# A graph attention kernel in float32 by split products: run-in reordered, the first unit's contraction by halves of W2, rows and passes of the last unit moved, the negated maximum by a reduction

## The chip, the cores and the metric

The kernel runs on one core of a Trainium2 chip. The metric is the device time of one execution in microseconds (us), lower is better; three executions are compared by their median.

## What is computed

`x` is 32 x 256 x 256, `adj` 32 x 256 x 256. Two stages stand one behind the other, each on a layer norm with relu of its input, each added back to it:

```python
h = maximum(layernorm(x), 0)
x = x + L0(h, adj)          # 3 layers: attention with masked softmax, layernorm, W1/gelu/W2, layernorm
h = maximum(layernorm(x), 0)
x = x + L1(h, adj)          # Wh = h W; e = leaky(e_src + e_dst), masked; softmax;
                            # weights under the 16th largest of a row become 0; elu(att @ Wh)
```

A layer of L0 is `attn = softmax(mask(leaky(si + sj + b)))`, `h = layernorm(x + attn @ x)`, `x = layernorm(h + gelu(h W1 + b1) W2 + b2)`, with W1 256 x 1024 and W2 1024 x 256.

## The kernel before

Two graphs of 256 nodes make a group, so there are 16 groups of 512 rows (TILES = 4 tiles of 128). L0 works through 48 units, unit t being group t % 16 in layer t // 16. L1 has 16 final steps, one per group. The whole state stays in SBUF.

Every product is made of three matmuls (`split_product`, L982 to L984): both operands are split in a rounded high part and a low rest, and hi x hi, hi x lo and lo x hi are added up. The high parts are written by ScalarE, the low parts by VectorE.

Each engine has its program written out by hand, and semaphores join them. In a unit TensorE issues `expand` (W1, 8 blocks f into z_ps), in between the transposed probabilities and the aggregation of unit t + 1, then `contract` (W2, 8 blocks for each of the 4 tiles c into y_ps), with `scores` of unit t + 2 and `transpose_h` of unit t + 1 between tiles 1 and 2. ScalarE does gelu and high parts, VectorE low parts (`feed_low`, L1413), residuals, statistics and logits, GpSimd (POOL) scale and shift rows.

The first unit of each layer (t = 0, 16, 32) takes new weights: `split_weights` makes W2's low parts on VectorE (L1443) in two chunks of 4 blocks, chunk 2 behind `feed_low` 3 and chunk 3 behind `feed_low` 6; `w_split` counts them. `contract(t, 0)` waits for chunk 3 in front of block 4.

The run-in is what stands ahead of unit 0: `enter(g)` is a group's statistics on VectorE (L1271, L1275) and its normalisation on ScalarE (L697), `target_scores` and `source_scores` are row products (L1313), `bias_terms(l)` are matmuls of one column each (L1064, 32 records a layer), and `keep_busy(n)` are n matmuls without use (L1072, 128x512, two records each).

In the final steps k = 0 to 15, VectorE runs in step k `result(k - 1)`, `final_logits(k + 1)`, `final_invert(k)`, `h_low` and `select(k + 1)`. `select` takes the eight largest of each row (L1647), negates the first (L1650, into neg_max, which ScalarE's `exps` wait for), replaces them (L1655), writes the row parts for the next group (`rows_low`, L1615), takes the next eight (L1663) and keeps the weights (L1672, counted by `kept_done`). `select(0)` stands ahead of step 0. GpSimd runs in step k, behind `kept_done` k + 1, a mask (L640) and two adds (L646, L650), and in steps 2, 3 and 4 ahead of them also the scale (L568), the shift (L573) and the input (L615) of the last unit's rows, whose statistics VectorE takes in step 4.

Of the kernel before, what the change touches and what calls it, by code (L numbers as in the profile page):

```python
# [5 lines left out]
def gnn_adjacency_kernel(nc, x, adj, vectors, attn_b, w1, b1, w2, w_out, a_out, diagonals, out):  # L6
# [55 lines left out]
    with ctx:  # L62
# [426 lines left out]
        def _(pool):  # L489
# [76 lines left out]
            def scale_rows(l, t):  # L566
                wait_alone(pool, norm2_done, t + 1)
                nc.gpsimd.tensor_tensor(unit_state(t), unit_state(t), row(l, "gamma2"), ALU.mult  # L568
                                        ).then_inc(gamma2_done, 1)

            def shift_rows(l, t):
                wait_alone(pool, gamma2_done, t + 1)
                nc.gpsimd.tensor_tensor(unit_state(t), unit_state(t), row(l, "beta2"), ALU.add  # L573
                                        ).then_inc(x_ready, 1)
# [36 lines left out]
            def add_input(d):  # L611

                wait_alone(pool, xin_loaded, DMA * (d + 1))
                wait_alone(pool, x_ready, t0 + d + 1)
                nc.gpsimd.tensor_tensor(unit_state(d), unit_state(d),  # L615
                                        w_raw[:, bass.ds(d % 2, 1), :].rearrange(
                                            "p s (c d) -> p (s c) d", c=TILES),
                                        ALU.add).then_inc(x1_done, 1)
# [66 lines left out]
            final_steps(pool, final_step, 6)  # L685
# [3 lines left out]
        def _(act):  # L689
# [123 lines left out]
            enter(1)  # L813
# [3 lines left out]
            transposed_hi(0)  # L817
            split_weights(0, (1,))
# [159 lines left out]
        def _(pe):  # L978
# [61 lines left out]
            def contract(t, c, w2=None):  # L1040
                at = slice(c * P, (c + 1) * P)
                for f in range(FB):
                    if w2 is not None and f == FB // 2:
                        pe.wait_ge(w_split, CHUNKS * (w2 + 1))
# [3 lines left out]
                    ins = split_product(y_ps[:, c, :], pairs, f == 0, f == FB - 1)  # L1048
                if c % 2:
                    ins.then_inc(y_done, 1)  # L1050

# [24 lines left out]
            def step(t, gathers=True, attends=True, w2=None, w1_next=None):  # L1076
# [15 lines left out]
                contract(t, 2)  # L1092
                contract(t, 3)
# [4 lines left out]
            keep_busy(6)  # L1098
# [6 lines left out]
            keep_busy(1)  # L1105
            pe.wait_ge(res1_done, 1)
            scores(1)
            bias_terms(1)
            bias_terms(2, 0, FB // 2)
            transpose_h((norm1_done, 1))  # L1110
            bias_terms(2, FB // 2, FB)
# [124 lines left out]
        def _(dve):  # L1236
# [63 lines left out]
            def adj_in_h_bias(g):  # L1300
                return h_bias[:, g % 2, :, :].bitcast(I32)
# [191 lines left out]
            def complete(t, gathers=True, l_after=None, l_weights=None, attend_0=False,  # L1493
# [29 lines left out]
                residual2(t, 0)  # L1523
# [9 lines left out]
                if targets:  # L1533
                    attention_columns()
                residual2(t, 1)
# [5 lines left out]
            enter(1)  # L1541
# [5 lines left out]
            least(0)  # L1547
            attended_low(0)
            enter_mask(1, adj_in_h_bias(1))
            dve.wait_ge(const_loaded, 2 * DMA)  # L1550
            nc.vector.tensor_copy(neg_diag[:, :], h[:, 0, 0:P]).then_inc(diag_set, 1)
            target_scores(0, 1, True)
            transposed_low(0)
            invert(0)
            source_scores(0, 1)
            split_weights(0, (0,))
# [4 lines left out]
            enter(2)  # L1561
            logits(1, True, second=True)
            least(1)
            split_weights(0, (1,))
            h_low(0)
            add_bias_terms()
            attended_low(1)
# [75 lines left out]
            def top_eight(d, p):  # L1643

                wait_alone(dve, leaky_done, d + 1)
                for c in range(TILES):
# [3 lines left out]
                nc.vector.tensor_scalar(neg_max[:, :], top8[:, :, 0], -1.0, None, ALU.mult  # L1650
                                        ).then_inc(max_done, 1)
# [41 lines left out]
            def select(d, p, follows=True):  # L1693
                top_eight(d, p)
                replace_top(d, p)
                if follows:
                    rows_low(d + 1)
                keep_top(d)
                keep(d, p)
# [4 lines left out]
            def final_step(k, p):  # L1704
# [13 lines left out]
                if isinstance(k, int) and k == 4:  # L1718
                    final_moments(GROUPS - 1)

            final_steps(dve, final_step, 6)
# [42 lines left out]
```

## Time and profile before

| | us |
|---|---|
| median of 3 runs | 1578.06 |
| lowest, highest | 1575.54, 1580.77 |
| the profiled execution | 1580.63 |
| its span, first to last instruction | 1578.8 |
| mean granted clock of TensorE over it | 0.99 |

All times in the rows are microseconds from the start of the span, of that one profiled execution. Clock is the granted share of 2.4 GHz: 0.50 is 1.2 GHz.

### The profile page before, as it was taken

The page shows a single profiled execution, that of the slowest core. Times are in us where ns is not written, and L with a number is a line of the kernel's source. Part 1 is how long each engine was busy: PE and PEld are TensorE (multiplying, and loading weights), DVE is VectorE, ACT ScalarE, POOL GpSimd, SP SyncE. Part 2 cuts the span into 40 slices and gives each one's busy share as a digit, 9 for nine tenths or more (in the row PEclk, how much of TensorE's full clock was granted, in tenths as well). Part 3 has the DMA queues.
Part 4 walks back from the last instruction along what each step waited for, and adds up shares of the span by engine and source line. Part 5 has one row for each costly group of instructions (what it writes and reads, how often), then busy time and mean ns, then how long its engine had stood idle before and what let it go on. Part 6 is the DMA issues. An engine that isn't in the chain of part 4 may idle for free. (4 is left out here: it accounts for less than half of the span.)

```text
span 1578.8 us, 34466 instructions
## 1 busy us (share of the span) xinstructions
PE 1539.1 (97%) x10250; PEld 1409.4 (89%) x10266; DVE 1358.7 (86%) x4028; ACT 1219.9 (77%) x2414; POOL 874.2 (55%) x724
## 2 busy tenths in 40 slices
PE   7999999999999999999999999999999999988997
PEld 5999999999998999999999988999999999977886
DVE  7799999999889787887878788888888887799997
ACT  5787888888877777777777787777777777678997
POOL 2364655556454554545555454666666666757673
PEclk8899999999999999999999999999999999999999
DMA  7201111020101000000000101100101010212322
GB/s 273 94 34 64 36 34 66 33 66 7 48 8 34 14 7 13 7 10 10 7 13 7 40 28 48 39 21 20 40 20 40 20 40 14 67 54 80 96 77 67
DMA packets 55057, 66.94 MB, mean 42 GB/s; under 512 B 2656, under 2 KB 47200, under 8 KB 54880
## 3 DMA queue, kind: packets, MB, share of 16 engines
q1 hardware_dynamic: 55008, 66.35, 13.1%
q8 instruction: 23, 0.38, 0.1%
q14 instruction: 26, 0.21, 0.0%
HBM read 53.76 MB, written 12.58 MB: 42 GB/s over the span
## 5 line engine op out<-in xcount | busy, mean ns | idle before, releaser
L982 PE MATMUL y_ps<-w_hi,gt_hi 128*128 128x256 f32 x1536 | 439.1, 286 | 6.2 <-DVE w_lo L1443 6.2
L983 PE MATMUL y_ps<-w_lo,gt_hi 128*128 128x256 f32 x1536 | 434.9, 283 | 0.0
L984 PE MATMUL y_ps<-w_hi,gt_lo 128*128 128x256 f32 x1536 | 434.9, 283 | 0.0
L764 ACT ACTIVATE z_ps<-z_ps,b_col 128x512 f32<-128x512 f32 x384 | 254.3, 662 | 148.7 <-PE z_ps L984 133.4
L1413 DVE TENSOR_TENSOR gt_lo<-z_ps,gt_hi 128x512 fp32r<-128x512 f32 x384 | 262.3, 683 | 54.5 <-ACT gt_hi L767 52.8
L982 PE MATMUL z_ps<-ht_hi,w_hi 128*128 128x512 f32 x768 | 305.2, 397 | 0.4 <-DVE ht_lo L1407 0.3
L982 PEld LDWEIGHTS y_ps<-w_hi,gt_hi 128*128 128x128 f32 x1536 | 294.9, 192 | 8.7 <-DVE w_lo L1443 6.8
L983 PE MATMUL z_ps<-ht_lo,w_hi 128*128 128x512 f32 x768 | 300.9, 392 | 0.0
L984 PE MATMUL z_ps<-ht_hi,w_lo 128*128 128x512 f32 x768 | 299.8, 390 | 0.0
L546 POOL TENSOR_TENSOR h_bias<-h,vec 128x1024 f32 (+1 forms) x48 | 116.2, 2421 | 330.5 <-DVE neg_max L1370 278.0
L983 PEld LDWEIGHTS y_ps<-w_lo,gt_hi 128*128 128x128 f32 x1536 | 295.0, 192 | 1.9
L984 PEld LDWEIGHTS y_ps<-w_hi,gt_lo 128*128 128x128 f32 x1536 | 294.8, 192 | 0.0
L767 ACT ACTIVATE gt_hi<-z_ps 128x512 fp32r<-128x512 f32 x384 | 229.8, 598 | 12.1
L568 POOL TENSOR_TENSOR state<-state,vec 128x1024 f32 (+1 forms) x48 | 115.7, 2411 | 128.4 <-DVE state L1262 122.7
L984 PEld LDWEIGHTS z_ps<-ht_hi,w_lo 128*128 128x128 f32 x768 | 144.6, 188 | 31.0
L982 PEld LDWEIGHTS z_ps<-ht_hi,w_hi 128*128 128x128 f32 x768 | 145.2, 189 | 26.7 <-DVE ht_lo L1407 0.8
L983 PEld LDWEIGHTS z_ps<-ht_lo,w_hi 128*128 128x128 f32 x768 | 145.2, 189 | 24.9
L1313 DVE SCALAR_TENSOR_TENSOR g_raw<-state,vec 128x256 bf16<-128x256 f32 (+1 forms) x384 | 150.3, 438 | 0.0
L756 ACT ACTIVATE h<-h,shift,rstd 128x256 f32<-128x256 f32 x192 | 99.9, 591 | 55.7 <-POOL shift L536 55.7
L551 POOL TENSOR_TENSOR h_bias<-h_bias,vec 128x1024 f32 (+2 forms) x48 | 115.0, 2395 | 33.0 <-DVE neg_max L1370 24.7
L573 POOL TENSOR_TENSOR state<-state,vec 128x1024 f32 (+1 forms) x48 | 117.1, 2439 | 10.3 <-POOL state L568 6.4
L731 ACT ACTIVATE prob<-prob,neg_max 128x256 f32<-128x256 f32 x192 | 95.4, 499 | 35.2 <-DVE neg_max L1370 35.2
(155 smaller groups left out, 3404.4 us busy)
## 6 DMA issues: line engine op xcount, KB each, us to landing
h_bias<-in_adj SPq DMA_DIRECT2D x18, 512.0 KB, 4.1
state<-in_x SPq DMA_DIRECT2D x16, 512.0 KB, 3.6
mask<-mask_store SPq DMA_DIRECT2D x32, 256.0 KB, 2.7
w_raw<-in_x SPq DMA_DIRECT2D x16, 512.0 KB, 3.5
out_x<-state SPq DMA_DIRECT2D x15, 512.0 KB, 3.2
w_raw<-in_adj SPq DMA_DIRECT2D x13, 512.0 KB, 4.7
w_raw<-in_w SPq DMA_DIRECT2D x10, 512.0 KB, 4.4
mask_store<-mask SPq DMA_DIRECT2D x16, 256.0 KB, 4.7
```

Of the source, the lines that this page charges most:

```text
L546: nc.gpsimd.tensor_tensor(hb, h[:, :, :], row(l, "gamma1"), ALU.mult).then_inc(gamma1_done, 1)
L551: nc.gpsimd.tensor_tensor(hb, hb, row(l, "b2"), ALU.add).then_inc(h_bias_done, 1)
L568: nc.gpsimd.tensor_tensor(unit_state(t), unit_state(t), row(l, "gamma2"), ALU.mult).then_inc(gamma2_done, 1)
L573: nc.gpsimd.tensor_tensor(unit_state(t), unit_state(t), row(l, "beta2"), ALU.add).then_inc(x_ready, 1)
L756: ins = nc.scalar.activation(h[:, c, :], h[:, c, :], ACT.Identity, scale=rstd[:, c:c + 1], bias=shift1[:, c:c + 1])
L764: nc.scalar.activation(z_ps[:, f % RING, :], z_ps[:, f % RING, :], ACT.Gelu, bias=b1_col[:, bass.ds(l * FB + f, 1)]).then_inc(g_done, 1)
L767: nc.scalar.activation(gt_hi[:, f, :], z_ps[:, f % RING, :], ACT.Copy).then_inc(g_hi_done, 1)
L982: nc.tensor.matmul(out_ap, l_hi, r_hi, start=(first and n == 0), stop=False)
L983: nc.tensor.matmul(out_ap, l_hi, r_lo, start=False, stop=False)
L984: ins = nc.tensor.matmul(out_ap, l_lo, r_hi, start=False, stop=(last and n == len(pairs) - 1))
L1313: ins = nc.vector.scalar_tensor_tensor(products[:, c, s, :], rows(c), 1.0, w, ALU.mult, ALU.mult, accum_out=src_dst[:, s, c:c + 1])
L1413: nc.vector.tensor_tensor(gt_lo[:, f, :], z_ps[:, f % RING, :], gt_hi[:, f, :].bitcast(F32), ALU.subtract).then_inc(g_split, 1)
```

## The change

- Run-in: VectorE's `enter(1)` goes behind `least(0)`, `enter(2)` behind `add_bias_terms`, and the products and weight splits between them change places; ScalarE's `enter(1)` goes behind `transposed_hi(0)`; TensorE starts with three idle matmuls instead of six, takes `bias_terms(1)` straight behind `aggregate(0)`, `bias_terms(2)` in one piece ahead of `transpose_h`, and two idle matmuls behind it.
- First unit of a layer: `contract` runs blocks 0 to 3 for all four tiles, then (behind `scores` and `transpose_h`) blocks 4 to 7 for all four. The wait for W2's second chunk stands ahead of the second half. VectorE's `residual2(t, 0)` moves from ahead of the logits to the end of the unit, since `y_done` now comes late for both.
- Final stage: ScalarE's `rows_hi(1)` goes ahead of `exps(48)`, and in `select(0)` VectorE's `rows_low(1)` goes ahead of the replacing. GpSimd's three passes over the last unit's rows are cut in halves of two tiles, one half in each of the steps 1 to 6, behind the step's mask and adds. The statistics of the last group go from step 4 to step 7. `neg_max` comes from a reduction over all eight values with `negate` in place of a multiplication of the first by -1.

```diff
-                if at == 2:
-                    scale_rows(last, UNITS - 1)
-                if at == 3:
-                    shift_rows(last, UNITS - 1)
-                if at == 4:
-                    add_input(GROUPS - 1)
...
                 if at != 0:
                     add_result(k - 1)
-                if at == 5:
+                tiles = (0, TILES // 2) if p else (TILES // 2, TILES)
+                if at in (1, 2):
+                    scale_rows(last, UNITS - 1, *tiles)
+                if at in (3, 4):
+                    shift_rows(last, UNITS - 1, *tiles)
+                if at in (5, 6):
+                    add_input(GROUPS - 1, *tiles)
+                if at == 8:
                     relu_root(2 * GROUPS - 1)
...
+            rows_hi(1)
             act.wait_ge(x1_done, GROUPS - 1)
             exps(UNITS, fprob[0], weight, 1.0)
-            rows_hi(1)
...
+            def contract_half(t, w2, half):
+
+                pe.wait_ge(w_split, CHUNKS * w2 + 3 + half)
+                for c in range(TILES):
+                    contract(t, c, half * FB // 2, (half + 1) * FB // 2)
...
                 if w2 is not None:
-                    pe.wait_ge(w_split, CHUNKS * w2 + 3)
-                contract(t, 0, w2)
-                contract(t, 1)
+                    contract_half(t, w2, 0)
+                else:
+                    contract(t, 0)
+                    contract(t, 1)
...
-                residual2(t, 0)
+                if w2 is None:
+                    residual2(t, 0)
...
-                nc.vector.tensor_scalar(neg_max[:, :], top8[:, :, 0], -1.0, None, ALU.mult
-                                        ).then_inc(max_done, 1)
+                nc.vector.reduce_max(neg_max[:, :], top8[:, :, :], AX.X, negate=True
+                                     ).then_inc(max_done, 1)
...
                 top_eight(d, p)
+                if isinstance(d, int) and d == 0:
+                    rows_low(d + 1)
                 replace_top(d, p)
...
-                if isinstance(k, int) and k == 4:
+                if isinstance(k, int) and k == 7:
                     final_moments(GROUPS - 1)
```

TensorE's run-in, from the first instruction to unit 0, before; between the two pieces stands the aggregation of unit 0:

```order
L1072 MATMUL y_ps<-ident 128x512 x6
L994 MATMUL s_ps<-ident,src_dst 128x128 x4
L1064 MATMUL y_ps<-b_col,w_raw 128x1 x16
L1072 MATMUL y_ps<-ident 128x512
L1005 MATMUL s_ps<-ident,prob 128x128 x8
...
L1072 MATMUL y_ps<-ident 128x512
L994 MATMUL s_ps<-ident,src_dst 128x128 x4
L1064 MATMUL y_ps<-b_col,state 128x1 x24
L1026 MATMUL z_ps<-ident,h 128x128 x8
L1064 MATMUL y_ps<-b_col,state 128x1 x8
```

And now:

```order
L1086 MATMUL y_ps<-ident 128x512 x3
L1002 MATMUL s_ps<-ident,src_dst 128x128 x4
L1078 MATMUL y_ps<-b_col,w_raw 128x1 x16
L1086 MATMUL y_ps<-ident 128x512
L1013 MATMUL s_ps<-ident,prob 128x128 x8
...
L1078 MATMUL y_ps<-b_col,state 128x1 x16
L1002 MATMUL s_ps<-ident,src_dst 128x128 x4
L1078 MATMUL y_ps<-b_col,state 128x1 x16
L1034 MATMUL z_ps<-ident,h 128x128 x8
L1086 MATMUL y_ps<-ident 128x512 x2
```

Three idle matmuls fewer stand ahead of the scores, one layer's bias terms stand ahead of the second scores, and real columns in place of bias terms stand right ahead of unit 0.

GpSimd's final steps 2 and 3, before:

```order
L568 TENSOR_TENSOR state<-state,vec 128x1024
L640 TENSOR_SCALAR mask<-h_bias 128x1024
L646 TENSOR_TENSOR state<-state,vec 128x1024
L650 TENSOR_TENSOR state<-state,vec 128x1024
L573 TENSOR_TENSOR state<-state,vec 128x1024
L640 TENSOR_SCALAR mask<-h_bias 128x1024
L646 TENSOR_TENSOR state<-state,vec 128x1024
L650 TENSOR_TENSOR state<-state,vec 128x1024
```

And now (L647 is the mask, L653 and L657 the adds, L569 and L576 half a scale and half a shift):

```order
L647 TENSOR_SCALAR mask<-h_bias 128x1024
L653 TENSOR_TENSOR state<-state,vec 128x1024
L657 TENSOR_TENSOR state<-state,vec 128x1024
L569 TENSOR_TENSOR state<-state,vec 128x512
L647 TENSOR_SCALAR mask<-h_bias 128x1024
L653 TENSOR_TENSOR state<-state,vec 128x1024
L657 TENSOR_TENSOR state<-state,vec 128x1024
L576 TENSOR_TENSOR state<-state,vec 128x512
```

The pass over the last unit's rows is half as long and stands behind the adds, no longer ahead of the mask.

VectorE's `select` of step 1, before:

```order
L1647 MAX top_lists<-prob 128x8 x4
L1650 TENSOR_SCALAR neg_max<-top_lists 128x4
L1655 MATCH_REPLACE g_raw<-top_lists,prob 128x256 x4
L1615 TENSOR_TENSOR w_hi<-z_ps,w_hi 64x512
L1663 MAX top_lists<-g_raw 128x8 x4
```

And now:

```order
L1667 MAX top_lists<-prob 128x8 x4
L1670 TENSOR_REDUCE neg_max<-top_lists 128x4
L1675 MATCH_REPLACE g_raw<-top_lists,prob 128x256 x4
L1635 TENSOR_TENSOR w_hi<-z_ps,w_hi 64x512
L1683 MAX top_lists<-g_raw 128x8 x4
```

One instruction takes another's place; the order is the same.

## Rows read from the trace of the kernel before

**Rows 1.** Part 1 of the page: busy time and share of each engine.
```profile
PE 1539.1 (97%) x10250; PEld 1409.4 (89%) x10266; DVE 1358.7 (86%) x4028; ACT 1219.9 (77%) x2414; POOL 874.2 (55%) x724
```

**Rows 2.** Waits: engine, tile and line, releaser, total, times, longest.
```profile
PE y_ps L982 <- DVE w_lo L1443: 6.2, 3, 2.9
```

**Rows 3.** Windows, run-in: stretch, length, busy PE PEld DVE ACT POOL, clock, DMA.
```profile
20.00:26.00 6.00, 4.50 (x13) 2.65 (x13) 5.21 (x19) 3.94 (x10) 0.73 (x1) 0.50 1.04 370
...
34.00:50.00 16.00, 16.00 (x69) 15.12 (x69) 8.98 (x25) 8.49 (x20) 10.36 (x11) 0.50 0.21 71
50.00:62.00 12.00, 12.00 (x65) 10.35 (x64) 9.30 (x22) 9.70 (x17) 1.04 (x1) 0.98 0.32 106
```

**Rows 4.** Timeline of TensorE in the run-in: start, duration, line, operation.
```profile
6.74 8.42 PE L1072 MATMUL y_ps<-ident 128*128 128x512 f32 x12 [6.74 <-DMA ident<-in_diagonals]
15.43 3.63 PE L1064 MATMUL y_ps<-b_col,w_raw 128*128 128x1 f32 x32
21.48 1.97 PE L1005 MATMUL s_ps<-ident,prob 128*128 128x128 f32 x8 [1.20 <-ACT prob L731]
...
41.38 3.41 PE L1064 MATMUL y_ps<-b_col,state 128*128 128x1 f32 x16
44.66 0.77 PE L982 MATMUL z_ps<-ht_hi,w_hi 128*128 128x512 f32 x1
```

**Rows 5.** Timeline of VectorE in the run-in.
```profile
9.74 1.40 DVE L1271 BATCH_NORM_STATS2 relu_stats<-state 128x6 f32<-128x256 f32 x4
...
15.70 0.69 DVE L1360 SCALAR_TENSOR_TENSOR prob<-s_ps,mask 128x512 f32<-128x512 f32 x1 [1.07 <-PE s_ps L994]
```

**Rows 6.** Timeline of TensorE, contraction of units 16 and 32.
```profile
503.34 0.28 PE L982 MATMUL y_ps<-w_hi,gt_hi 128*128 128x256 f32 x1
...
507.74 0.58 PE L982 MATMUL y_ps<-w_hi,gt_hi 128*128 128x256 f32 x1 [2.81 <-DVE w_lo L1443]
...
520.70 0.40 PE L982 MATMUL z_ps<-ht_hi,w_hi 128*128 128x512 f32 x1
...
953.11 0.39 PE L982 MATMUL y_ps<-w_hi,gt_hi 128*128 128x256 f32 x1 [2.94 <-DVE w_lo L1443]
```

**Rows 7.** Windows, behind the wait of unit 16, columns as in rows 3.
```profile
508.00:511.20 3.20, 3.20 (x16) 3.20 (x17) 3.16 (x17) 2.96 (x5) 0.19 (x1) 0.51 0.00 0
```

**Rows 8.** Timeline of ScalarE, unit 16: the rows that transpose_h waits for.
```profile
508.22 2.08 ACT L756 ACTIVATE h<-h,shift,rstd 128x256 f32<-128x256 f32 x4 [3.39 <-POOL shift L536]
```

**Rows 9.** Windows of line L1650 alone: stretch, length, DVE busy, clock, DMA.
```profile
1400.00:1460.00 60.00, 8.99 (x5) 1.00 0.23 70
...
sum 209.00, DVE 13.04; mean DVE 3.26
```

**Rows 10.** Timeline of VectorE and GpSimd, final steps 2 and 9.
```profile
1417.65 2.37 POOL L646 TENSOR_TENSOR state<-state,vec 128x1024 f32<-128x1024 f32 x1
1417.84 2.20 DVE L1650 TENSOR_SCALAR neg_max<-top_lists 128x4 f32<-128x4 f32 x1
...
1504.89 0.17 DVE L1650 TENSOR_SCALAR neg_max<-top_lists 128x4 f32<-128x4 f32 x1
...
1510.97 2.77 POOL L640 TENSOR_SCALAR mask<-h_bias 128x1024 bf16<-128x1024 int32 x1 [3.41 <-DVE w_raw L1672]
```

**Rows 11.** Windows, one final step without the stall, columns as in rows 3.
```profile
1503.00:1514.10 11.10, 11.05 (x71) 9.85 (x71) 10.86 (x31) 10.92 (x28) 7.48 (x4) 1.00 0.30 94
```

**Rows 12.** Timeline of VectorE: MAX8 of a final step, and rows_low(1).
```profile
1382.56 0.69 DVE L1615 TENSOR_TENSOR w_hi<-z_ps,w_hi 64x512 fp32r<-64x512 f32 x1 [1.11 <-ACT w_hi L853]
...
1503.38 1.40 DVE L1647 MAX8 top_lists<-prob 128x8 f32<-128x256 f32 x4
```

**Rows 13.** Timeline of VectorE and GpSimd, W2's chunk 2 in unit 16.
```profile
497.60 2.40 POOL L568 TENSOR_TENSOR state<-state,vec 128x1024 f32<-128x1024 f32 x1 [3.68 <-DVE state L1262]
497.97 3.11 DVE L1443 TENSOR_TENSOR w_lo<-w_raw,w_hi 128x1024 fp32r<-128x1024 f32 x1
506.47 1.22 DVE L1443 TENSOR_TENSOR w_lo<-w_raw,w_hi 128x1024 fp32r<-128x1024 f32 x1
```

More of the change, by code:

```diff
@@ L609, in _, with add_input @@
             last, t0 = LAYERS - 1, (LAYERS - 1) * GROUPS
-            def add_input(d):
+            def add_input(d, c0=0, c1=TILES):
                 wait_alone(pool, xin_loaded, DMA * (d + 1))
                 wait_alone(pool, x_ready, t0 + d + 1)
[L615 to L618, printed above, removed]
+                part = unit_state(d)[:, c0:c1, :]
+                ins = nc.gpsimd.tensor_tensor(part, part,
+                                              w_raw[:, bass.ds(d % 2, 1), :].rearrange(
+                                                  "p s (c d) -> p (s c) d", c=TILES)[:, c0:c1, :],
+                                              ALU.add)
+                if c1 == TILES:
+                    ins.then_inc(x1_done, 1)
             def last_step(d):
@@ L812, in _ @@
             attend(0)
-            enter(1)
             edge_scores(0)
@@ L817, in _ @@
             transposed_hi(0)
+            enter(1)
             split_weights(0, (1,))
@@ L1038, in expand, with contract @@
                                for k in range(KB)]).then_inc(z_done, 1)
[L1040 to L1044, printed above, removed]
+            def contract(t, c, f0=0, f1=FB):
+                at, whole = slice(c * P, (c + 1) * P), f1 - f0 == FB
+                for f in range(f0, f1):
                     if c == 0:
@@ L1047, in contract @@
                     pairs = [(gt_hi[:, f, at], gt_lo[:, f, at], w2_hi[:, f, :], w2_lo[:, f, :])]
-                    ins = split_product(y_ps[:, c, :], pairs, f == 0, f == FB - 1)
-                if c % 2:
+                    begins = f == 0 and (whole or c % 2 == 0)
+                    ends = f == FB - 1 and (whole or c % 2 == 1)
+                    ins = split_product(y_ps[:, c, :], pairs, begins, ends)
+                if c % 2 and f1 == FB:
                     ins.then_inc(y_done, 1)
+            def contract_half(t, w2, half):
+                pe.wait_ge(w_split, CHUNKS * w2 + 3 + half)
+                for c in range(TILES):
+                    contract(t, c, half * FB // 2, (half + 1) * FB // 2)
             def bias_terms(l, f0=0, f1=FB):
@@ L1091, in step @@
                     transpose_h((norm1_done, t + 2))
-                contract(t, 2)
-                contract(t, 3)
+                if w2 is not None:
+                    contract_half(t, w2, 1)
+                else:
+                    contract(t, 2)
+                    contract(t, 3)
                 if w1_next is not None:
@@ L1097, in _ @@
             pe.wait_ge(ident_loaded, DMA)
-            keep_busy(6)
+            keep_busy(3)
             scores(0)
@@ L1534, in complete @@
                     attention_columns()
+                if w2 is not None:
+                    residual2(t, 0)
                 residual2(t, 1)
@@ L1560, in _ @@
             combine_stats(norm1_index(0))
-            enter(2)
+            source_scores(0, 1)
+            split_weights(0, (1,))
             logits(1, True, second=True)
             least(1)
-            split_weights(0, (1,))
             h_low(0)
             add_bias_terms()
+            enter(2)
             attended_low(1)
@@ L1694, in select @@
                 top_eight(d, p)
+                if isinstance(d, int) and d == 0:
+                    rows_low(d + 1)
                 replace_top(d, p)
-                if follows:
+                if follows and not (isinstance(d, int) and d == 0):
                     rows_low(d + 1)
```

38 lines of the change are left out of this document (20 added, 18 removed).

## The prediction

> **What bounds the kernel.** I read the page's busy times first. TensorE is busy 97% of the span [rows 1], so a change counts where TensorE waits, where its clock is down, or where another engine paces it. The list of waits, taken for TensorE, shows where it waits: 6.2 us for W2's low part, in three places [rows 2]. The windows of the run-in show the clock: granted 0.50 from 20 to 26 us and through all of 34 to 50 us [rows 3]. The timeline of the final steps shows the pace. A step without a stall lasts 11.1 us, with TensorE busy 11.05 and VectorE 10.86 of it [rows 11]; neither has room, so what VectorE loses there is lost by the kernel. The edits thus fall on four places that follow each other, and their gains add up.
>
> **1. The negated maximum: -10.3.** L1650 reads four numbers per partition. It takes 0.17 us at 1504.89, but 2.20 at 1417.84, and there it ends at 1420.04, with GpSimd's add of 1417.65 (ends 1420.02) [rows 10]. It does not compute in that time; it waits for GpSimd. Over all 16 calls it takes 13.04 us, of which 8.99 are in the five calls between 1400 and 1460 [rows 9]; 16 x 0.17 is 2.7, so 10.3 us are stall, on the engine that paces the steps. The trace before holds no tensor reduction. Two things remove the stall. GpSimd's extra pass no longer stands ahead of mask and adds, so in steps 2 to 4, which have a full pass, the adds end as in the other steps, and 3 x 2.03 = 6.1 of the 10.3 would go with L1650 as it was. The other 4.2 go only if the reduction doesn't wait. The maxima over 128x256 elements, which GpSimd also works beside, take 1.40 for four all the same (at 1503.38) [rows 12], so reading alone is no reason to wait.
>
> The Trainium skill ("SBUF — State Buffer", Who interferes with whom) says that `tensor_scalar` can take the port pair that VectorE shares with GpSimd, and that `tensor_reduce` on trn2 never does. L1650's stall agrees with the first half; no run here shows the second. By the rule all 10.3 us go; without it, 6.1.
>
> The reduction reads 32 numbers instead of 4. Its cost lies between that of L1650 (0.17) and of one maximum of 256 elements (1.40 / 4 = 0.35): +0 to +0.18 a step, and I take +0.03, since 32 is much nearer to 4; 16 x 0.03 = 0.5 us.
>
> **2. rows_low(1) sooner: -1.0.** In `select(0)` VectorE waits 1.11 us for ScalarE's `rows_hi(1)` [rows 12], which was queued behind `exps(48)`. Moved ahead on both engines, it is there in time. I take 1.0, for VectorE paces what follows; the bounds are 0 and 1.1.
>
> **3. The half passes: +0.5.** In a step without a stall GpSimd is idle for 3.41 us ahead of the mask at 1510.97, so from 1507.56 [rows 10]. A half pass is half of 2.40 [rows 13], 1.2 us, and ends at about 1508.9. The keep pass, four instructions of 0.4 us that end at 1510.5, starts at 1508.8 and reads both inputs from SBUF. That such a pass waits for GpSimd, rows 13 show: L1443 takes 1.22 us alone, and 3.11 when it is started 0.37 us into a GpSimd pass (that pass ends at 500.00, and 1.1 us later L1443 too). So five of the six steps with a half pass may lose about 0.1 us. Bounds: 0, and 6 x 1.2 = 7.2 if a whole half pass stood in the way.
>
> Final statistics moved from step 4 to 7 cost VectorE the same 1.8 us there: 0. `rows_hi(1)` delays ScalarE's `exps(48)` by nothing, since that waited for the maximum. Sum for the final stage: -10.3 + 0.5 - 1.0 + 0.5 = **-10.3**.
>
> **4. The first unit of a layer: -6.6.** In unit 16 TensorE starts `contract` at 503.34, does 12 matmuls, waits 2.81, and starts unit 17 at 520.70 [rows 6]: 17.36 us. The wait comes with a second price: behind it the clock is down, 16 matmuls take 3.2 us (0.20 each) in the window 508 to 511.2 at a clock of 0.51 [rows 7], where the first 12 took 0.12 each; 16 x 0.08 = 1.3. The chunk is ready at 507.7. Now 48 matmuls come first, 503.34 + 48 x 0.119 = 509.05, and the wait is gone. But now `scores` and `transpose_h` come sooner, and they get a wait of their own: ScalarE's rows for `transpose_h` are done at 508.22 + 2.08 = 510.30 [rows 8]; transposes until 511.15, the second 48 until 516.85. That is 3.85 sooner than 520.70. ScalarE and VectorE follow: edges and `least` come off the same earlier scores, and `ht_lo` is due at some 516.5, just in time. In unit 32 the wait was 2.94 [rows 6] with no drop of the clock; less the new wait of about 0.7 it gives -2.3. In unit 0 the rest of the 6.2 is 0.45, and there `transpose_h`'s rows are ready. Sum -3.85 - 2.3 - 0.45 = -6.6. `residual2(t, 0)` at the end costs VectorE 0.7 us where it last waited for TensorE anyhow: 0. Bounds: -3 (the new waits grow to the 2.8 of the old) and -8.
>
> **5. The run-in: -3.0, between -0.6 and -5.** Ahead of unit 0's logits VectorE drops `enter(1)`, 1.40 [rows 5] and about 0.4 for its second part, and TensorE drops half of its 12 records of 8.42 us, which ran at half clock: three matmuls are 6 x 0.86 = 5.1 us and end at 11.9 instead of 15.2 [rows 4]. VectorE had waited 1.07 for TensorE [rows 5]; all in all the maximum, and `exps(0)` with it, comes 2.3 us sooner. Whether this reaches the end depends on `bias_terms(0)`, which TensorE runs between: its data were there at 15.43 at the latest, I take 15.0, so they don't move. 32 records take 3.63 us at full clock (0.113 each), and at half clock 16 took 3.41 (0.213 each) [rows 4], so 32 take 6.8. Before, the clock was down by 20 us, behind these one-column records [rows 3]. Now TensorE has done nothing but them since 12.6, so I expect the fall in the middle of them: 10 at full, 22 at half, 15.0 + 1.1 + 4.7 = 20.8, plus an idle matmul of 1.7: the transposes at 22.5, where they stood at 21.48 [rows 4]. A loss of 1.0, of which 0.5 is won back in an aggregation wholly at full clock. Then 32 bias records at full (3.6), scores (0.5), 32 at half (6.8) and eight transposes (1.7) end at 42.0, against 41.38. Here lies the gain: unit 0 used to be preceded by 16 more bias records, started at 44.66 and ran at half clock up to 50.3, losing 2.9 us; two idle matmuls with real columns stand there now, and the clock should be back at about 43.5, so that unit 0 starts at 44.5 at full clock: -0.2 - 2.9 = -3.0. Bounds: all of `bias_terms(0)` at half clock and the clock back only at 47, -0.6; all at full clock, -5. GpSimd's `relu_root(2)` and the bias rows behind it end some 9 us later, at about 54, where VectorE wants them at 54; that is the cover, and it is thin.
>
> **Sum.** -10.3 - 6.6 - 3.0 = -19.9. Against the profiled execution's own 1580.63 this gives 1560.7. Its median is 2.6 us lower; of that I count 1.3 as the fall of the clock in unit 16, which need not happen in every execution and which goes anyway, and 1 us as what the other executions had less in general. Predicted: **1560**.
>
> **Rivals.**
> - The reduction waits for GpSimd as L1650 did. For it: same engine, same memory, same moment. Against it: the eight maxima beside it don't wait. 4.2 of the 10.3 stay: 1564. Chance 0.10.
> - The keep pass is held up for a half pass, or ScalarE or GpSimd becomes the bound of the final steps. For it: 10.92 of 11.1 us of ScalarE are busy [rows 11]. Against it: what is removed is a wait, and nothing is added to ScalarE. Up to 6.7 more than counted: 1567. Chance 0.10.
> - The run-in gives nothing or loses, by bias terms at half clock that push everything behind them: 1563 to 1565. For it: TensorE has less real work before 20 us than it had. Chance 0.15.
> - Slower than before: with three idle matmuls and longer stretches of one-column records, TensorE does not get its full clock for a long time. Each microsecond at half clock loses 0.5; it decides from 40 us of it more than now. The place is units 0 and 1. Against it: dense matmuls of unit 0 brought the clock back within 6 us [rows 3, 4]. Above 1580. Chance 0.02.
> - The halves move the wait of units 16 and 32 instead of removing it, and the reorder of the final stage doesn't help: no gain that can be told, 0.05.
>
> The forecast has the remaining 0.58. About 0.3%, 4.7 us, is what a measurement of this kernel tells from no change; all rivals but the last two lie beyond it: faster 0.93, same 0.05, slower 0.02. The range takes in both bounds of the run-in, and the first three rivals: 1554 to 1569.
>
> **What the new profile would show.** The reduction's 16 calls sum to 3 to 4 us instead of 13; the steps from 2 on are 11.1 to 11.3 us apart, but step 7 about 13. TensorE's waits for w_lo are gone, and there are small ones for ScalarE's rows h or scores in units 16 and 32; the unit's `contract` to next `expand` is 13.5 us. The clock is full from about 43.5. I am wrong if a new wait of over 1 us appears in a final step, if the clock is still at half beyond 47 us, or if unit 0's VectorE waits for `h_bias`.

## The result and the profile after

| | before | changed |
|---|---|---|
| median, us | 1579.41 (4 runs, 1575.54 to 1584.01) | 1563.50 (4 runs, 1562.22 to 1565.18) |
| profiled execution, us | 1580.63 | 1562.77 |
| its span, us | 1578.8 | 1561.0 |

The ratio is 0.9896, 95% interval 0.9876 to 0.9916. A second set of five runs gave 1564.0 and 0.9905 (0.9888 to 0.9921). The medians are 15.9 us apart, the two profiled executions 17.9; the stretches below are those of the profiled ones.

Three fixed places divide the two traces: TensorE's first `expand` matmul of a unit (tile z_ps from ht_hi), and in the final stage the 16 instructions that write neg_max. The first forecast adds the run-in's 3.0 and unit 0's 0.45.

| stretch | forecast | measured |
|---|---|---|
| to the start of unit 2 | -3.45 | 103.17 to 101.84: -1.33 |
| unit 16 | -3.85 | 32.17 to 28.50: -3.67 |
| units 32 and 33 | -2.3 | 58.31 to 56.53: -1.78 |
| first to last neg_max | -10.3 | 181.03 to 169.90: -11.13 |
| sum | -19.9 | -17.9 |

Line numbers shift: L982 is now L990, L994 L1002, L1005 L1013, L1026 L1034, L1064 L1078, L1072 L1086, L1650 L1670, L1672 L1692, L568 L569, L640 L647, L1407 L1424, L1313 L1330, L1615 L1635, L756 L764. TensorE's waits (tile and line, releaser, total, times, longest), against [rows 2]:

```profile
...
PE z_ps L990 <- DVE ht_lo L1424: 4.4, 3, 2.9
PE y_ps L1078 <- DMA h<-in_diagonals: 2.6, 1, 2.6
...
PE s_ps L1002 <- DVE g_raw L1330: 1.2, 3, 0.6
...
PE z_ps L1034 <- ACT h L764: 0.6, 2, 0.3
```

The 6.2 us for w_lo are gone. The longest wait for ht_lo, 2.9, is in the first final step (at 1383.27), where TensorE waited 1.7 before (at 1390.77). A wait of 2.6 for the diagonals is new, in the run-in. TensorE's timeline there (start, duration), against [rows 4]:

```profile
15.46 6.99 PE L1078 MATMUL y_ps<-b_col,w_raw 128*128 128x1 f32 x32 [2.61 <-DMA h<-in_diagonals]
...
31.21 3.63 PE L1078 MATMUL y_ps<-b_col,state 128*128 128x1 f32 x32
...
35.17 6.73 PE L1078 MATMUL y_ps<-b_col,state 128*128 128x1 f32 x32
43.50 2.88 PE L1086 MATMUL y_ps<-ident 128*128 128x512 f32 x4
45.82 0.79 PE L990 MATMUL z_ps<-ht_hi,w_hi 128*128 128x512 f32 x1
```

And windows of it (stretch, length, busy PE PEld DVE ACT POOL, granted clock, DMA), against [rows 3]:

```profile
16.00:22.00 6.00, 6.00 (x30) 6.00 (x29) 5.16 (x18) 2.72 (x9) 2.67 (x3) 0.50 1.06 395
...
28.00:34.00 6.00, 5.93 (x50) 5.93 (x50) 5.37 (x21) 5.02 (x7) 0.00 (x0) 0.96 0.63 223
...
36.00:44.00 8.00, 8.00 (x37) 7.84 (x38) 4.68 (x16) 3.90 (x9) 2.17 (x3) 0.50 0.09 23
...
46.00:50.00 4.00, 4.00 (x22) 3.21 (x21) 3.79 (x12) 3.94 (x10) 2.08 (x3) 1.00 0.71 216
```

All of `bias_terms(0)` now runs at 1.2 GHz: the clock fell at 14.8, while TensorE stood in the wait for the diagonals. Unit 0 runs at 2.4 GHz, where 34 to 50 us were at 0.50 before. Unit 16 on TensorE, against [rows 6, 7]; the window behind it shows the clock at 1.00:

```profile
502.05 0.28 PE L990 MATMUL y_ps<-w_hi,gt_hi 128*128 128x256 f32 x1
...
508.14 0.62 PE L1002 MATMUL s_ps<-ident,src_dst 128*128 128x128 f32 x4 [0.18 <-DVE g_raw L1330]
509.03 1.09 PE L1034 MATMUL z_ps<-ident,h 128*128 128x128 f32 x8 [0.27 <-ACT h L764]
...
515.71 0.40 PE L990 MATMUL z_ps<-ht_hi,w_hi 128*128 128x512 f32 x1
```

```profile
503.00:516.00 13.00, 12.55 (x104) 12.09 (x103) 12.29 (x42) 8.69 (x21) 3.47 (x6) 1.00 0.07 21
```

Final step 3 on GpSimd and VectorE, against [rows 9, 10]:

```profile
1408.54 2.37 POOL L657 TENSOR_TENSOR state<-state,vec 128x1024 f32<-128x1024 f32 x1 [0.20 <-POOL state L653]
1410.86 1.29 POOL L569 TENSOR_TENSOR state<-state,vec 128x512 f32<-128x512 f32 x1
1414.34 2.77 POOL L647 TENSOR_SCALAR mask<-h_bias 128x1024 bf16<-128x1024 int32 x1 [2.19 <-DVE w_raw L1692]
```

```profile
1408.42 0.19 DVE L1670 TENSOR_REDUCE neg_max<-top_lists 128x4 f32<-128x32 f32 x1
...
1412.39 1.67 DVE L1692 SCALAR_TENSOR_TENSOR w_raw<-vec,top_lists,w_raw 128x256 f32<-128x256 f32 x4
```

The reduction takes 0.19 us, and the group of its 16 calls (busy in all, mean ns) 3.0 instead of 13.04:

```profile
L1670 DVE TENSOR_REDUCE neg_max<-top_lists 128x4 f32<-128x32 f32 x16 | 3.0, 187 | 1.7
```

### The profile page after: what moved, and what is told of

It reads as the page before. It is cut to its first block and busy times, and to the rows that moved or that the text cites. A ratio compares the mean times of both kernels' runs of the same rounds, so it can differ in the third digit from the quotient of the medians.

```text
span 1561.0 us, 34426 instructions
## 1 busy us (share of the span) xinstructions
PE 1537.2 (98%) x10262; PEld 1408.3 (90%) x10262; DVE 1348.6 (86%) x4028; ACT 1219.2 (78%) x2414; POOL 879.8 (56%) x727
## 5 line engine op out<-in xcount | busy, mean ns | idle before, releaser
L990 PE MATMUL y_ps<-w_hi,gt_hi 128*128 128x256 f32 x1536 | 438.0, 285 | 0.0
L990 PE MATMUL z_ps<-ht_hi,w_hi 128*128 128x512 f32 x768 | 304.9, 397 | 0.5 <-DVE ht_lo L1424 0.3
L990 PEld LDWEIGHTS y_ps<-w_hi,gt_hi 128*128 128x128 f32 x1536 | 294.2, 192 | 1.9
L569 POOL TENSOR_TENSOR state<-state,vec 128x1024 f32 (+2 forms) x49 | 115.9, 2365 | 121.4 <-DVE state L1279 121.4
L990 PEld LDWEIGHTS z_ps<-ht_hi,w_hi 128*128 128x128 f32 x768 | 144.7, 188 | 27.2 <-DVE ht_lo L1424 1.3
L1330 DVE SCALAR_TENSOR_TENSOR g_raw<-state,vec 128x256 bf16<-128x256 f32 (+1 forms) x384 | 150.6, 439 | 1.2 <-ACT state L705 1.2
L764 ACT ACTIVATE h<-h,shift,rstd 128x256 f32<-128x256 f32 x192 | 100.0, 591 | 56.0 <-POOL shift L536 56.0
```

The source lines that it names most:

```text
L569: ins = nc.gpsimd.tensor_tensor(part, part, row(l, "gamma2", c1 - c0), ALU.mult)
L764: ins = nc.scalar.activation(h[:, c, :], h[:, c, :], ACT.Identity, scale=rstd[:, c:c + 1], bias=shift1[:, c:c + 1])
L990: nc.tensor.matmul(out_ap, l_hi, r_hi, start=(first and n == 0), stop=False)
L1330: ins = nc.vector.scalar_tensor_tensor(products[:, c, s, :], rows(c), 1.0, w, ALU.mult, ALU.mult, accum_out=src_dst[:, s, c:c + 1])
```

## The experiments

Twelve runs, the last of them the changed kernel once more. The comparison is with the kernel before on the same chip; "units 0+1" is from unit 0's first `expand` matmul to unit 2's, and "final" from the first to the last neg_max, both from the profile.

| kernel | median | ratio, 95% interval | unit 2 starts | units 0+1 | final |
|---|---|---|---|---|---|
| before (first profile) | 1578 to 1582 | 1 | 103.17 | 58.51 | 181.03 |
| changed (first profile) | 1563.50 | 0.9896 (0.9876, 0.9916) | 101.84 | 56.02 | 169.90 |
| e1 reduction alone | 1572.44 | 0.9939 (0.9922, 0.9955) | 102.57 | 58.12 | 172.93 |
| e2 changed, scalar pass | 1569.35 | 0.9921 (0.9904, 0.9937) | 102.60 | 56.05 | 174.54 |
| e3 halves alone | 1575.91 | 0.9957 (0.9940, 0.9974) | 103.63 | 57.46 | 181.04 |
| e4 run-in alone | 1580.99 | 0.9997 (0.9984, 1.0010) | 102.07 | 56.49 | 181.07 |
| e5 busy before bias | 1560.98 | 0.9869 (0.9838, 0.9899) | 102.78 | 56.98 | 169.67 |
| e6 own semaphore | 1561.43 | 0.9882 (0.9853, 0.9912) | 98.72 | 56.12 | 169.65 |
| e7 bias behind | 1566.44 | 0.9911 (0.9883, 0.9940) | 104.01 | 56.05 | 170.82 |
| e8 semaphore and busy | 1562.69 | 0.9886 (0.9856, 0.9916) | 101.34 | 56.00 | 169.67 |
| e9 old tail | 1565.61 | 0.9914 (0.9894, 0.9934) | 103.72 | 57.77 | 170.86 |
| e10 rows later | 1564.11 | 0.9905 (0.9885, 0.9925) | 101.23 | 56.18 | 171.26 |
| e11 semaphore, no busy | 1560.69 | 0.9887 (0.9869, 0.9905) | 98.30 | 56.07 | 169.71 |
| e12 changed again | 1564.00 | 0.9905 (0.9888, 0.9921) | 102.94 | 55.84 | 169.69 |

The changed kernel's run-in alone moves by 1.7 us between profiles (101.23 in e10, which has the same run-in, 102.94 in e12), so a difference of 1 us in the column of unit 2 tells nothing by itself. The intervals of the ratio of the changed kernel and of e5 to e12 all overlap, too; what tells these apart is one profile each.

### The negated maximum: e1 and e2

e1, on the kernel before:

```diff
-                nc.vector.tensor_scalar(neg_max[:, :], top8[:, :, 0], -1.0, None, ALU.mult
+                nc.vector.reduce_max(neg_max[:, :], top8[:, :, :], AX.X, negate=True
```

> The kernel before with only the negated maximum as one reduction; GpSimd's order, rows_low, contraction and run-in as before. Theory A (the reduction never waits for GpSimd, the scalar pass did): each of the 16 calls takes about 0.19 us, 3 us in all instead of 13.0, even in steps 2 to 4 where GpSimd's full pass still stands ahead of the adds; the span falls by 9.5 to 10.3, to 1569 or so. Theory B (the gain came from GpSimd's reorder, and the reduction waits when a GpSimd pass runs under it): about 2 us each in steps 2 to 4, 6 to 9 us in all, and the span falls by 0 to 4. Theory C (GpSimd's mask or adds, or ScalarE, which VectorE's stall gave time, become the wait): the calls are short but the steps stay at 12 us and more, a fall under 6.

e2 is the same edit backwards, on the changed kernel.

> The changed kernel with the negation as the scalar pass of four numbers again; everything else, GpSimd's halves too, as changed. My step 1 said that the reorder alone takes 6.1 of the 10.3 us away: then the calls of the scalar pass sum to about 7 us, and the time is 4.2 us above the changed kernel, some 1567. Rival: the halves stand under the scalar pass as the full pass did, or the adds meet it in all steps, so the reorder gives nothing by itself: about 13 us of calls and 10 us above, 1573. Other rival: the reorder did it all, 3 us of calls and no difference.

With the reduction alone, its calls sum to 3.04 us although GpSimd's full passes still stand ahead of the adds: theory A's first half, and the end of theories B and C. But the final stage is only 8.1 us shorter, not 10 (the medians, 9.4 apart, can't tell the two). The windows of e1's step 3, and of one without GpSimd's extra pass, show it on VectorE (busy DVE is the third number behind the length):

```profile
1417.17:1428.91 11.74, 11.20 (x72) 9.85 (x71) 11.51 (x30) 11.03 (x27) 9.86 (x5) 1.00 0.29 89
...
1465.39:1476.53 11.14, 11.14 (x72) 9.87 (x71) 10.90 (x31) 10.96 (x27) 7.53 (x4) 1.00 0.31 95
```

VectorE is busy 0.61 us more, and its timeline has the place: the first of the four keep passes of L1672 takes 1.10 us instead of 0.47, and ends at 1422.23, just behind GpSimd's add (1421.95):

```profile
1419.58 2.37 POOL L650 TENSOR_TENSOR state<-state,vec 128x1024 f32<-128x1024 f32 x1 [0.20 <-POOL state L646]
```

```profile
1421.13 1.10 DVE L1672 SCALAR_TENSOR_TENSOR w_raw<-vec,top_lists,w_raw 128x256 f32<-128x256 f32 x1
```

Before, all 64 records of L1672 took 0.48: the stalled L1650 brought VectorE to them late, when the add was over. So part of the stall is given back, some 0.6 us in each of the three steps with a full pass: with the stalls' 10.0 this makes the 8.1. In the changed kernel the half pass ends at 1412.15 and the keep pass starts at 1412.39. The Trainium skill ("SBUF — State Buffer", Who interferes with whom) says that a VectorE instruction with two SBUF inputs contends with a GpSimd instruction that reads SBUF, and that `tensor_reduce` on trn2 never does; both agree with these rows. e1 has a further loss of 1.5 us in unit 32, where the clock is at 0.50 from 954 to 957 behind the wait for w_lo, as [rows 7] showed for unit 16.

e2 has the order and the halves without the reduction. Its 16 calls:

```profile
L1670 DVE TENSOR_SCALAR neg_max<-top_lists 128x4 f32<-128x4 f32 x16 | 6.8, 427 | 1.7
```

13.04 to 6.8 is 6.2 for the order, 6.8 to 3.0 is 3.8 for the reduction: the forecast's 6.1, and its 4.2 less 0.5. The 6.2 are the three long stalls of the steps with a full pass, 2.20, 2.21 and 2.25, which are 0.17 now. The short ones of some 1.47 stay, and the one behind the last group's statistics has moved with them, from the seventh call to the tenth. No run parts the place behind the adds from the cut in halves. The final stage is 4.6 us longer than in the changed kernel, of which 0.7 is not the reduction's: `norm2`'s pass in final step 1 takes 2.10 us, for which see e10. In stage time the two edits overlap: 8.1 by the reduction alone, 6.5 by the order (with the rows edit) alone, 11.1 together. The rivals of no effect and of all the effect fall.

### The contraction by halves: e3

```diff
                 if w2 is not None:
-                    pe.wait_ge(w_split, CHUNKS * w2 + 3)
-                contract(t, 0, w2)
-                contract(t, 1)
+                    contract_half(t, w2, 0)
...
+                    contract_half(t, w2, 1)
```

> The kernel before with only the contraction of a layer's first unit by halves of W2 (and its residual pass at the end). Theory (waits for w_lo vanish, smaller ones for scores and rows appear): unit 16 shorter by 3.7 us (2.8 of wait and 0.8 to 1.3 of clock), unit 32 by 1.8 to 1.9, unit 0 by 0.4; of the last 0.3 or more is given back in unit 1, so 5.5 to 5.9 us in all. Rival: the clock falls in unit 16 all the same behind the new waits, and 4.5 come off. Rival: the gain in unit 0 is kept when the run-in is the old one, 6.0.

Unit 16 takes 28.51 us instead of 32.17 and unit 32 28.90 instead of 30.80; the median is 5.9 below the kernel before:

```profile
489.00 0.50 PE L982 MATMUL z_ps<-ht_hi,w_hi 128*128 128x512 f32 x1
...
517.51 0.40 PE L982 MATMUL z_ps<-ht_hi,w_hi 128*128 128x512 f32 x1
```

The clock is at 1.00 throughout unit 16 in all eleven profiled kernels with halves, and fell there in all three without (before, e1, e4). The rival in which the clock falls all the same is out. What units 0 and 1 gain is less sure: 0.5 by e4 against the changed kernel (56.49 to 56.02), 1.05 by e3 against the kernel before (58.51 to 57.46), while e1, with the same run-in and no halves, has 58.12. So the rival of 6.0 can't be told from the 5.5 to 5.9.

### The run-in: e4 and e9

e4 has the run-in of all three engines on the kernel before; its TensorE part, which e9 undoes at the end alone, is

```diff
-            keep_busy(6)
+            keep_busy(3)
...
-            keep_busy(1)
+            bias_terms(1)
...
-            bias_terms(1)
-            bias_terms(2, 0, FB // 2)
+            bias_terms(2)
             transpose_h((norm1_done, 1))
-            bias_terms(2, FB // 2, FB)
+            keep_busy(2)
```

> The kernel before with only the reordered run-in on TensorE, VectorE and ScalarE. Theory read from the changed kernel's trace: bias_terms(0) waits 2.6 us for the diagonals, then runs at half clock throughout (32 records in 7.0 us), unit 0 starts about 1.2 us later than before but at full clock, and unit 1 starts 1.2 to 1.8 us sooner; 1.3 us come off in the end. Rival (my forecast of 3.0 holds where the other edits don't take part of it back): 3 us. Rival (the run-in's gain is only unit 0's contraction by halves, given back): 0. In the same trace unit 0's wait for W2's low part would be 0.45 or somewhat more.

> The changed kernel with the end of TensorE's run-in as it was: half of bias_terms(2), unit 0's transpose_h, the other half of bias_terms(2), and no keep_busy ahead of unit 0. My step 1 put the run-in's gain here (2.9 us, as unit 0 starts at full clock instead of half). Theory A (it is here): transpose_h about 3 us sooner than 41.76, unit 0's first matmul at 43.5 to 45 but at half clock for 3 to 6 us, so unit 1 starts 1 to 3 us later than in the changed kernel. Theory B (what counts is when the clock comes back, and matmuls of keep_busy only spend time that unit 0's own matmuls would use to bring it back): unit 1 starts within 0.5 us of the changed kernel, or sooner.

e4's median is 0.8 us below the kernel before, inside its interval; its profile has -1.1 at unit 2. The profile fits the first theory, but neither it nor the medians rule out the rival of 0. e4 starts unit 0 later, and has its units 0 and 1 in 56.49 us instead of 58.51:

```profile
16.06 6.99 PE L1064 MATMUL y_ps<-b_col,w_raw 128*128 128x1 f32 x32 [3.27 <-DMA h<-in_diagonals]
...
45.58 1.14 PE L982 MATMUL z_ps<-ht_hi,w_hi 128*128 128x512 f32 x1
```

e9 tells what the new tail does:

```profile
40.92 1.97 PE L1034 MATMUL z_ps<-ident,h 128*128 128x128 f32 x8 [2.81 <-ACT h L764]
42.68 3.41 PE L1078 MATMUL y_ps<-b_col,state 128*128 128x1 f32 x16
45.95 0.77 PE L990 MATMUL z_ps<-ht_hi,w_hi 128*128 128x512 f32 x1
```

```profile
46.00:49.40 3.40, 3.40 (x11) 2.71 (x12) 3.17 (x11) 1.90 (x3) 1.03 (x1) 0.50 0.65 178
50.00:54.00 4.00, 4.00 (x20) 3.35 (x19) 3.27 (x6) 3.44 (x7) 3.71 (x4) 1.00 0.72 213
```

Unit 0 runs at half clock until 50, and units 0 and 1 take 57.77 us, 1.75 more. `transpose_h` is not 3 us sooner, as theory A had it, since it now waits 2.81 for h; so the tail's gain is the clock alone. Against this stands the time of the two idle matmuls. Net, unit 2 starts 1.9 or 0.8 us sooner with the new tail, by the profile that e9 is held against (101.84 or 102.94). The medians of the same chip are 1.6 apart, but e9's final stage is 1.2 longer than e12's in the profiles, for a reason that lies there (see e10), so they don't settle it.

No run takes the run-in's edits on VectorE and ScalarE, or the three idle matmuls for six, by themselves.

### Where the run-in's forecast went: e5 to e8, e11

exps(0) are done at 19.27 us in the changed kernel, and TensorE's transposes of them start at 24.15, behind the bias terms in TensorE's queue; ScalarE has waited 6.84 us:

```profile
26.10 1.09 ACT L749 ACTIVATE pt_hi<-s_ps 128x512 fp32r<-128x512 f32 x2 [6.84 <-PE s_ps L1013]
```

Three cures were tried: fill the wait (e5), remove it (e6), put the bias terms behind (e7).

```diff
             scores(0)
+            keep_busy(3)
             bias_terms(0)
```

> The changed kernel with three more matmuls of keep_busy between scores(0) and bias_terms(0), so that TensorE has real columns to work on through the 2.6 us in which it waits for the diagonals. Theory A (the clock fell because of that wait): the clock stays at 1.00 into the bias terms, their 32 records take 3.6 to 4.5 us instead of 7.0, transposes of unit 0 stand at 21 to 21.5 instead of 24.15, and the run-in ends 2 to 3 us sooner; 1561. Theory B (one-column records let the clock go wherever they stand first, as they did before by 20 us): the first 10 to 20 at full clock, the rest at half, 5 to 5.8 us, 1 to 2 us sooner. Theory C (what comes behind is bound elsewhere, by loads or VectorE): transposes sooner, start of unit 0 not.

```profile
16.91 4.55 PE L1078 MATMUL y_ps<-b_col,w_raw 128*128 128x1 f32 x32 [0.89 <-DMA h<-in_diagonals]
```

```profile
13.00:19.50 6.50, 5.61 (x34) 3.82 (x32) 5.75 (x28) 4.12 (x12) 0.00 (x0) 1.00 1.08 374
```

The bias terms take 4.55 us, with the clock full until 19.6: between theories A and B. But in this execution the loads landed 1.4 us later (ident at 7.50 instead of 6.13), and later the clock stayed at 0.50 up to 46.5; unit 2 starts at 102.78. The median is 2.5 below the first of the changed kernel, from other runs. Whether filling the wait pays is open.

```diff
-            sp.dma_start(h[:, 0, 0:P], diagonals[:, P:2 * P]).then_inc(const_loaded, DMA)
+            sp.dma_start(h[:, 0, 0:P], diagonals[:, P:2 * P]).then_inc(diag_loaded, DMA)
...
-                    pe.wait_ge(const_loaded, 2 * DMA)
+                    pe.wait_ge(const_loaded, DMA)
```

> The changed kernel with the load of the diagonals on a semaphore of its own. They share one with the load of the constants now, and bias_terms(0), which reads only the constants and W1, waits for both. W1's second half lands at about 13.2 us by its row. Theory A (the 2.6 us wait is only that shared semaphore): bias_terms(0) starts at 13.2, at full clock, takes 3.7 to 5 us, the transposes then wait for exps(0), done at 19.3, and stand at 19.4 instead of 24.15, with the clock at half by then; unit 0 starts 3 to 5 us sooner. Theory B (the loads go on binding): bias_terms(1) or the mask of unit 1 waits for its load, and less than 1 us arrives at unit 0.

```profile
14.53 5.53 PE L1079 MATMUL y_ps<-b_col,w_raw 128*128 128x1 f32 x32 [1.41 <-DMA w_raw<-in_w]
...
21.77 1.61 PE L1014 MATMUL s_ps<-ident,prob 128*128 128x128 f32 x8
...
42.60 1.19 PE L991 MATMUL z_ps<-ht_hi,w_hi 128*128 128x512 f32 x1
```

The wait is now for W1 alone. Unit 0 starts 3.2 us sooner than in the changed kernel, though ident came 0.8 later: theory A. By the medians this isn't settled: e6's ratio is 0.9882, the changed kernel's 0.9896 and 0.9905, and the intervals overlap.

e7 moves one line:

```diff
             scores(0)
-            bias_terms(0)
...
             aggregate(0)
+            bias_terms(0)
             bias_terms(1)
```

> The changed kernel with bias_terms(0) moved behind the aggregation of unit 0, ahead of bias_terms(1). Theory A (what costs the run-in is that TensorE's queue holds the transposes back until 24.15 while exps(0) is done at 19.3): transposes at 19.4, pt_lo and the aggregation 4 us sooner, but TensorE then has 96 bias records between 27 and unit 0, 11 to 20 us by the clock; unit 0 starts at 42 to 44.5 instead of 45.8, gain 1 to 3 us. Theory B (TensorE's own sum of records binds the run-in): no gain, or up to 2 us lost, as 64 of the 96 records run at half clock.

```profile
19.23 1.97 PE L1013 MATMUL s_ps<-ident,prob 128*128 128x128 f32 x8 [5.72 <-ACT prob L739]
...
26.19 3.63 PE L1078 MATMUL y_ps<-b_col,w_raw 128*128 128x1 f32 x32
29.68 6.79 PE L1078 MATMUL y_ps<-b_col,state 128*128 128x1 f32 x32
...
37.23 6.83 PE L1078 MATMUL y_ps<-b_col,state 128*128 128x1 f32 x32
```

Theory B: the transposes are at 19.23, but 96 one-column records then stand between the aggregation and unit 0, two thirds of them at half clock, and unit 0 starts at 47.96, 2.1 or 0.9 us later than in the two profiles of the changed kernel. TensorE's own queue binds the run-in. (Of the 2.4 by which e7's median lies above e12's, 1.1 may be its final stage, see e10.)

e8 is e6 with `keep_busy(3)` and e11 is e6 with nothing where it has `keep_busy(1)`, ahead of `transpose_prob(0)`.

> As the kernel with the semaphore of its own, and three matmuls of keep_busy instead of one between bias_terms(0) and the transposes of unit 0, so that TensorE has real columns until exps(0) is done. Theory A: the transposes stand at 19.4 at full clock, the aggregation starts at about 22.5, and unit 0 starts 4 to 6 us sooner than in the changed kernel; 1558 to 1560. Theory B (the clock falls all the same behind the one-column records): as with the semaphore alone, or 1 us worse, for three matmuls at half clock take 5.1 us and end at 22.

> The kernel with the semaphore of its own, and no keep_busy between bias_terms(0) and unit 0's transposes. In the kernel with the semaphore the bias terms ended at 20.1 and one matmul of keep_busy at half clock stood in front of the transposes, which exps(0) had been ready for since 19.3. Theory A (it only stands in the way): transposes at 19.9 instead of 21.8, unit 0 starts 1 to 1.9 us sooner than with the semaphore alone, 4 to 5 us sooner than in the changed kernel: about 1558. Theory B (it brought the clock back): the clock returns later, the aggregation runs at half, and 1 us or nothing is left.

```profile
19.24 5.47 PE L1087 MATMUL y_ps<-ident 128*128 128x512 f32 x6
24.50 1.50 PE L1014 MATMUL s_ps<-ident,prob 128*128 128x128 f32 x8
```

```profile
13.94 5.47 PE L1079 MATMUL y_ps<-b_col,w_raw 128*128 128x1 f32 x32 [1.07 <-DMA w_raw<-in_w]
19.34 1.97 PE L1014 MATMUL s_ps<-ident,prob 128*128 128x128 f32 x8
```

e8 is theory B: six records (three idle matmuls) take 5.47 us, the transposes stand at 24.50, and most of the semaphore's gain is gone (unit 2 at 101.34). In e11 the transposes are at 19.34, but of the 2.4 us that they are sooner than in e6, 0.4 arrive at units 0 and 2: theory A for the place, nearer to B for the amount (bias_terms(1) and scores(1) then fall into half clock, 4.14 and 1.09 us instead of 3.63 and 0.63). It is the fastest by its profile (span 1557.3) and by median on its chip: 1560.69 (1559.12 to 1564.07) against 1564.00 (1563.75 to 1565.54) of e12. The two intervals of the ratio overlap, so this 0.2% is likely, not settled.

### The rows of the final stage: e10

```diff
-            rows_hi(1)
...
+            rows_hi(1)
```

> The changed kernel with rows_hi(1) and rows_low(1) where they stood, behind exps and at the end of select(0). Theory A (my step 1: the rows edit gives 1.0, measured 0.74 between the negated maxima of steps 0 and 1): that distance grows from 11.69 to 12.4, all else stays, +0.7. Theory B (the 0.74 came from GpSimd's reorder, since the kernel with the reduction alone and the one with halves alone both have 12.43): 11.7, no difference.

The distance from step 0 to step 1 is 12.54 instead of 11.69, and VectorE's wait is back:

```profile
1372.29 0.19 DVE L1670 TENSOR_REDUCE neg_max<-top_lists 128x4 f32<-128x32 f32 x1
1375.16 0.69 DVE L1635 TENSOR_TENSOR w_hi<-z_ps,w_hi 64x512 fp32r<-64x512 f32 x1 [1.11 <-ACT w_hi L861]
```

Theory A: 0.85. The distance from step 1 to 2 is 13.15, too, where it is 12.66 and 12.42 in the two profiles of the changed kernel. VectorE's and GpSimd's timelines have the reason. `norm2`'s four passes in final step 1, first in e10:

```profile
1390.38 2.10 DVE L1279 TENSOR_SCALAR state<-state,mean_var,rstd 128x256 f32<-128x256 f32 x4
1390.75 2.99 POOL L647 TENSOR_SCALAR mask<-h_bias 128x1024 bf16<-128x1024 int32 x1 [5.61 <-DVE w_raw L1692]
```

and in e12:

```profile
1391.35 1.38 DVE L1279 TENSOR_SCALAR state<-state,mean_var,rstd 128x256 f32<-128x256 f32 x4
1392.66 2.77 POOL L647 TENSOR_SCALAR mask<-h_bias 128x1024 bf16<-128x1024 int32 x1 [6.55 <-PE s_ps L1195]
```

They take 2.10 us where GpSimd's mask starts 0.37 us into them, and 1.38 where it starts 1.31 in. These 0.72 make up the rest, so in these profiles the rows edit is worth 1.57 us (171.26 to 169.69). The gain isn't sure: all five kernels with the old order (before, e1, e3, e4, e10) have the long passes, but so have three of the nine with the new one, e2, e7 and e9, where the mask starts 0.55 to 0.73 us in. They also wait 0.41 to 0.47 us for w_hi there. The medians, 1564.11 and 1564.00, don't show it; e10's profile had the run-in 1.7 us shorter.

### The changed kernel again: e12

> The changed kernel once more, on the same chip as the others of this call, to compare with. 1563 to 1564; its run-in differs from the first profile by up to 1 us, as the loads land up to 1.4 us apart from run to run.

## Why the prediction was right where it was, and where not

The time was forecast 3.5 us too low (1560 for 1563.5), inside its range of 1554 to 1569. Of this, 2.0 us are the sum, 19.9 for 17.9. The other 1.5 are how a median lies to its profiled execution: I took 0.7 off, and the changed kernel's median is 0.7 above.

- **Step 1, negated maximum:** right, and shown. Order 6.2 (forecast 6.1), reduction 3.8 (4.2 - 0.5), no waiting for GpSimd even with a full pass under it (e1). The cost of the reduction was 0.02 a call, not 0.03. What I had not seen is that the parts don't add: without the order, the keep pass takes part of the stall over (e1). One reading was off: the window of [rows 9] cuts the fifth call at 1460, so the five calls have 9.6 us and not 8.99; the total of 13.04 stands.
- **Step 2, rows:** 0.85 by e10, 0.74 by the first profiles, forecast 1.0. A second effect, in no term of mine, added 0.72: `norm2`'s pass in final step 1 came clear of GpSimd's mask (2.10 us before, 1.38 in both profiles of the changed kernel).
- **Step 3, half passes, +0.5:** the mechanism exists, as e1 shows, where a whole GpSimd add stands under the keep pass. In the changed kernel the half pass ends 0.24 us before the keep pass starts, so it costs 0. This and the second effect of step 2 are why the final stage gave 11.1 for a forecast of 10.3; without them the sum would have missed by more, so part of its closeness is luck.
- **Step 4, first unit of a layer:** 5.9 of 6.6. Unit 16 (3.67 of 3.85) came as worked out, the fall of the clock there is gone, and the small waits for scores and rows h are in the profile. Unit 0's 0.45 fits 0.47 by e4, though other profiles have up to 1.05. Unit 32's term was 0.5 too large: besides the waits of 0.34 and 0.28 for scores and h, ht_lo came 0.2 to 0.3 late to unit 33, as `least` on VectorE waited for ScalarE and one of its passes took 1.20 us instead of 0.41.
- **Step 5, run-in, -3.0: this step failed in size.** It measured -0.9 (-1.33 less unit 0's 0.47) and -1.1 (e4), near the bound of -0.6, and with the same run-in -1.5 in e10's profile and +0.2 in e12's (unit 2 at 102.94 against 103.17, less the 0.47). With e4's median inside its interval, a gain of the run-in isn't shown at all. Two of its terms missed. I let 10 of the 32 records of `bias_terms(0)` run at full clock from 15.0, with the transposes at 22.5; all ran at half clock, from 15.46, and the transposes stood at 24.15, so unit 0 started 1.2 later (2.4 in e12), not 0.2 sooner. Before them TensorE now waits 2.6 us, since it does three matmuls of keep_busy less and reaches the shared semaphore early, and the clock fell in that wait; e6 shows that the wait is not for its data. And the clock in unit 0 gave 2.0 (58.51 to 56.49 in e4), not 2.9. The clock was back at 45.5 and, in e12, at 47.0, not at 43.5.
- **Rivals.** "The run-in gives nothing or loses, by bias terms at half clock that push everything behind them" had the right mechanism and is about what came: -1.5 to +0.2 by profiles, nothing told by the medians. Its price of 1563 to 1565 is where the median fell. The others did not come: no reduction waits, from step 2 on no distance between final steps is longer than 11.14 but the one with the moved statistics (13.03), and the clock is full from 45.5 or 47.

## What to carry to other kernels

A stall behind a shared resource must be costed together with what it delays: removing it can bring a later instruction into the same collision (1.9 us of 10 in e1), unless the other engine's pass is moved or cut too. An edit that moves VectorE's timing by a microsecond can also free or catch an instruction that it doesn't touch (0.72 us in e10). Ahead of a busy engine's queue, look for semaphores that two loads share: a reader of the first waits for the second, and it shows only when that engine gets early. Idle matmuls that only keep TensorE's clock up can pay right ahead of dense work (1.75 us in units 0 and 1, 0.8 to 1.9 net of their own time), and cost in full, and at half clock twice, where others wait behind them (5.47 us for three in e8).

## What the runs showed of the hardware

- Stretches of 128x1 matmuls ran with a granted clock of 0.50, or saw it fall, though TensorE is busy in them by the profile: 6.00 of 6.00 us at 0.50 in the window from 16 to 22 us, and a fall at 35.3 us, behind the 32 records that started at 31.21. A record takes 0.113 us at full and 0.21 at half clock.
- The place where the clock first fell varies. With six matmuls of keep_busy ahead it was 16.9 us (e3), 18.6 (e1) and 19.6 (before and e5), with three between 12.4 (e9) and 16.3 (e12), in the changed kernel's first profile 14.8, inside a wait. A difference between two kernels of 1 us in the run-in can be this alone.
- A `tensor_scalar` pass over 128x256 can be slowed beside GpSimd too. `norm2`'s four in final step 1 take 1.38 us in e12 and 2.10 in e9, where a mask pass of GpSimd starts 0.55 us into them. With a wait of 0.47 for w_hi this makes the 1.2 us by which e7's and e9's final stages are longer.
